# Routing inside the second expert stage, per image, with rows turned by DMA and weights split during attention

## What was changed

The router stage is gone. The weights are loaded and split during the attention, whose large tiles now lie in a buffer that is free then. The expert stage normalises the rows on ScalarE, stores them in DRAM by chunk and loads them back turned by DMA, for the shared experts and for the logits. Each image is routed one chunk ahead of the shared chunk of its number: six matmuls per tile for the logits, then `choose` and `place` on VectorE. Every expert has its own region of 8192 + 512 slots, so a slot is known once the images before it are counted; the end of each region alone is filled with zeros. When all eight images are placed, `list_chunks` lists expert and first row of each routed chunk and the place of each token's results. Expert numbers are loaded into registers by groups of chunks instead of twice a chunk.

```diff
+            for q in range(NCHUNK):
+                sp.wait_ge(s_row, TC * (q + 1))
+                sp.dma_start(xrow[q * CHUNK:(q + 1) * CHUNK].rearrange("(t p) c -> p t c", p=P),
+                             row[:, TC * q % RR:TC * q % RR + TC, :]).then_inc(s_rst, 16)
+                sp.wait_ge(s_rst, 16 * (q + 1))
+                if q > 1:
+                    sp.wait_ge(s_xt[q % 2], 48 * (q // 2))
+                for a, dst in enumerate((xh, xb, xl)):
+                    sp.dma_start_transpose(dst[:, q * CHUNK:(q + 1) * CHUNK].unsqueeze(1),
+                                           xrow[q * CHUNK:(q + 1) * CHUNK, a * P:(a + 1) * P]).then_inc(s_xt[q % 2], 16)
...
+            sp.wait_ge(s_tab, 1)
+            ends = nc.values_load_multi_w_load_instructions(
+                plan.ends[0:1, :], engines=(mybir.EngineType.SP,), min_val=0, max_val=E1 * REGION - CHUNK)[1]
+            for r in ends:
+                sp.dma_start(xs[at(r, CHUNK)].rearrange("(p t) c -> p t c", p=P),
+                             zero.unsqueeze(1).to_broadcast([P, TC, ROW])).then_inc(s_clear, 16)
+            sp.wait_ge(s_clear, 16 * E1)
+            for i, sem in enumerate(s_sc):
+                sp.wait_ge(sem, 32 * (T // RR))
...
             for c in range(XBUF):
-                turned(c, c)
...
+            nc.gpsimd.affine_select(out=lower[:], in_=lower[:], compare_op=ALU.is_gt, fill=0.0, base=0,
+                                    pattern=[[1, P]], channel_multiplier=-1).then_inc(s_set, 1)
             for t in range(T):
+                if t % TI == 0:
+                    pool.wait_ge(s_slot, t // TI + 1)
                 pool.wait_ge(s_row, t + 1)
                 for ab in range(2):
                     nc.gpsimd.indirect_dma_start(
                         out=xs, out_offset=bass.IndirectOffsetOnAxis(ap=plan.slot[ab][:, t:t + 1], axis=0),
                         in_=row[:, t % RR, :], in_offset=None).then_inc(s_sc[t % RR], 16)
+            pool.wait_ge(s_where, 1)
...
+            def logits(g, par, begin=False):
+                for sem in s_xt:
+                    pe.wait_ge(sem, 48 * (g + 1))
+                for j in range(TI):
+                    o, cols = side_logits[par][:, j * NR:(j + 1) * NR], at((g * TI + j) * P, P)
+                    terms = [(x, rs[:, b, s]) for x, b in ((xh, 0), (xl, 0), (xb, 1)) for s in range(2)]
+                    for m, (x, r) in enumerate(terms):
+                        last = nc.tensor.matmul(o, x[:, cols], r, start=(begin and j == 0 and m == 0),
+                                                stop=(m == len(terms) - 1), skip_group_check=True)
+                last.then_inc(s_log, 1)
+            def ranks(g, par, begin=False):
+                pe.wait_ge(s_mask, g + 1)
+                nc.tensor.matmul(side_rank[par][:, 0:TI * E1], lower[:], mask[:].rearrange("p t e -> p (t e)"),
+                                 start=begin, stop=False, skip_group_check=True)
+                for j in range(TI):
+                    n = TI - j
+                    last = nc.tensor.matmul(side_rank[par][:, (j + 1) * E1:], ones[:],
+                                            mask[:, j, :].unsqueeze(1).to_broadcast([P, n, E1]),
+                                            start=False, stop=(j == TI - 1), skip_group_check=True)
+                last.then_inc(s_rank, 1)
...
+                        load_experts(0, 1)
+                    hidden(ahead, experts[0][b.buf + 1 if b.routed else 0])
+                elif ahead is not None:
                     hidden(ahead)
                 down(b)
+                if routes_in(b):
+                    first = isinstance(b.chunk, int) and b.chunk == 0
+                    if b.n == 1:
+                        pe.wait_ge(s_acc, 2 + b.chunk)
+                        logits(b.chunk + AHEAD_ROUTE, 1 - b.par, first)
+                    if b.n == 3:
+                        ranks(b.chunk + AHEAD_ROUTE, 1 - b.par, first)
...
+            logits(0, 0, True)
+            pe.wait_ge(s_set, 3)
             for n in range(2):
                 hidden(Hidden(0, 0, 0, n, n, n))
-            walk_hidden(pe, step)
+            ranks(0, 0, True)
+            walk_hidden(pe, step, load_experts)
...
+            def rows(t, slots, js, scattered=None):
+                for j in js:
+                    if not isinstance(t, int) or t + j >= XR:
+                        act.wait_ge(s_row, t + j - XR + 1)
+                    nc.scalar.activation(xd[:, j % XR, :], X[:, at(t + j), :].rearrange("p o c -> p (o c)"), ACT.Identity,
+                                         bias=plan.nbias[:, at(t + j)], scale=plan.rstd[:, at(t + j)]).then_inc(s_xd, 1)
+                for j in js:
+                    act.wait_ge(s_xd, t + j + 1)
+                    if scattered is not None:
+                        act.wait_ge(s_sc[slots + j], scattered)
+                    nc.scalar.activation(row[:, slots + j, 0:C], xd[:, j % XR, :], ACT.Copy).then_inc(s_rhi, 1)
+            def exp(g):
+                act.wait_ge(s_sub, g + 1)
+                nc.scalar.activation(ex[:], prob[:, :, 0:NR], ACT.Exp, scale=1 / RSCALE).then_inc(s_exp, 1)
...
-                if b.phase == 0:
-                    for j in rows_at(b, b.n):
-                        row_hi(b, j)
+                if rows_in(b):
...
+            def choose(g, par):
+                pc = Count(dve, s_plan)
+                pc.n = g * (CHOOSE + PLACE)
+                dve.wait_ge(s_log, g + 1)
+                lg = side_logits[par].rearrange("p (t e) -> p t e", e=NR)
+                pc.link(v.tensor_reduce(red[:], lg[:, :, 0:E1], AX.X, ALU.max))
+                pc.link(v.tensor_tensor(prob[:, :, 0:E1], lg[:, :, 0:E1], bc(red[:], E1), ALU.subtract))
+                v.tensor_scalar(prob[:, :, E1], lg[:, :, E1], -1.0, sgb[:, 0:1], ALU.mult, ALU.subtract)
+                for j in range(TI):
+                    last = v.max(top[:, j, :], prob[:, j, 0:E1])
+                pc.link(last)
+                pc.link(v.tensor_copy(top[:, :, 2:8], fill[:].to_broadcast([P, TI, NFILL])))
+                dve.sem_inc(s_sub, 1)
+                for j in range(TI):
+                    last = v.match_replace(rest[:, j, 0:NR + NFILL], top[:, j, :], prob[:, j, 0:NR + NFILL], 1.0)
+                pc.link(last)
+                v.tensor_scalar(mask[:], rest[:, :, 0:E1], 0.0, None, ALU.is_gt).then_inc(s_mask, 1)
...
+            def place(g, par):
+                pc = Count(dve, s_plan)
+                pc.n = g * (CHOOSE + PLACE) + CHOOSE
+                tiles = at(g * TI, TI)
...
+                pc.link(v.tensor_tensor(red[:], red[:], om[:], ALU.mult))
+                pc.link(v.tensor_tensor(comb[:], comb[:], bc(red[:], E1), ALU.mult))
+                dve.wait_ge(s_rank, g + 1)
+                rank = side_rank[par][:, 0:TI * E1].rearrange("p (t e) -> p t e", e=E1)
+                pc.link(v.tensor_tensor(run[:], rank, base[:].to_broadcast([P, TI, E1]), ALU.add))
...
+                pc.link(v.tensor_tensor(sel[:], comb[:], sel[:], ALU.subtract))
+                pc.link(v.tensor_reduce(plan.gate[1][:, tiles], sel[:], AX.X, ALU.add))
+                pc.link(v.tensor_tensor(both[:], both[:], big[:], ALU.subtract))
+                v.tensor_scalar(plan.slot[0][:, tiles], big[:], 1.0, None, ALU.subtract)
+                v.tensor_scalar(plan.slot[1][:, tiles], both[:], 1.0, None, ALU.subtract).then_inc(s_slot, 1)
...
+            def list_chunks():
+                dve.wait_ge(s_slot, NIMG)
+                lc = Count(dve, s_ch)
+                lc.n = ch.n
...
+                lc.link(v.tensor_reduce(local[:], over[:], AX.X, ALU.add))
+                lc.link(v.tensor_tensor(local[:], count[:, :, 0], local[:], ALU.subtract))
+                lc.link(v.tensor_scalar(local[:], local[:], float(CHUNK), None, ALU.mult))
+                lc.link(v.tensor_scalar(plan.expert[:], owner[:], float(C), None, ALU.mult))
+                lc.link(v.scalar_tensor_tensor(out=plan.rows[:], in0=owner[:], scalar=float(REGION), in1=local[:],
...
+                each = [P, T, E1]
+                for ab in range(2):
+                    lc.link(v.tensor_scalar(rank1[:, :, 0], plan.slot[ab][:], 1.0, None, ALU.add))
+                    lc.link(v.tensor_tensor(moved[:], base0[:].to_broadcast(each), rank1[:].to_broadcast(each), ALU.is_le))
+                    lc.link(v.tensor_tensor(moved[:], moved[:], move[:].to_broadcast(each), ALU.mult))
+                    lc.link(v.tensor_reduce(shifted[:], moved[:], AX.X, ALU.add))
+                    lc.link(v.tensor_tensor(plan.result[ab][:], rank1[:, :, 0], shifted[:], ALU.add))
...
-                    if b.n > 0:
-                        for j in rows_at(b, b.n - 1):
-                            row_low(b, j)
-                    for j in rows_at(b, b.n):
-                        normalise(b, j)
...
+                    if b.chunk == PHASE_A - 1 and b.n == 0:
+                        list_chunks()
```

(170 more changed lines are left out.)

347 lines of the change are left out of this document (98 added, 249 removed).

## What the kernel has to compute

```python
def _L1_ffn_ref(x, router_w, w_gate, w_up, w_down, ws_gate, ws_up, ws_down, sg_w, sg_b):
    E, H, HS, TOPK_ROUTED = 8, 192, 768, 2
    probs = jax.nn.softmax(x @ router_w, axis=-1)
    gates, idx = jax.lax.top_k(probs, TOPK_ROUTED)
    gates = gates / jnp.sum(gates, axis=-1, keepdims=True)
    dense_g = jnp.sum(jax.nn.one_hot(idx, n_exp, dtype=x.dtype) * gates[..., None], axis=-2)
    g = jax.nn.silu(jnp.einsum('bsd,edh->bseh', x, w_gate))
    u = jnp.einsum('bsd,edh->bseh', x, w_up)
    expert_out = jnp.einsum('bseh,ehd->bsed', g * u, w_down)
    routed = jnp.einsum('bse,bsed->bsd', dense_g, expert_out)
    shared = jax.nn.silu(x @ ws_gate) * (x @ ws_up) @ ws_down
    alpha = jax.nn.sigmoid(x @ sg_w + sg_b)
    return alpha * shared + (1.0 - alpha) * routed
...
t = t + _L1_ffn_ref(_ln_t(t), ...)
```

## Where the time went without the edit

| | us |
|---|---|
| median of 3 runs | 3220.13 (3206.36 to 3234.22) |
| the profiled execution, and its span | 3220.21, 3218.5 |
| attention | 2154.5 to 2402 |
| router stage | 2403.2 to 2532 |
| first matmul of the expert stage | 2532.2 |
| TensorE, VectorE, ScalarE, GpSimd busy in the span | 2442.5, 2047.3, 1270.4, 994.0 |

### Profiler output for the unedited kernel

One profiled execution on the slowest core, in us unless ns is written; L12 is line 12 of the kernel. 1 busy time (PEld: TensorE's weight loads), 2 busy tenths in 40 slices (PEclk: granted clock), 3 DMA queues, 4 the chain that ended last, 5 costly groups with the idle time before them and its releaser, 6 DMA issues. The chain is left out here.

```text
span 3218.5 us, 54182 instructions
## 1 busy us (share of the span) xinstructions
PE 2442.5 (76%) x16492; PEld 1714.6 (53%) x16493; DVE 2047.3 (64%) x5257; ACT 1270.4 (39%) x3021; POOL 994.0 (31%) x921
## 2 busy tenths in 40 slices
PE   5636666667666617599999999989977477999687
PEld 4535545545445515376777777756665244555344
DVE  7776666757657679566666666664569644544355
ACT  2323333334434333355555555543323133455122
POOL 2066665666666444000000000000015266000554
PEclk8858777777878765699999999987775688999798
DMA  7677776677777502444343344344002011454232
GB/s 233 193 242 247 238 235 226 228 246 237 241 235 246 194 4 69 69 92 85 86 80 91 77 85 85 79 121 140 0 11 76 23 63 63 114 139 129 79 91 75
DMA packets 264286, 423.90 MB, mean 132 GB/s; under 512 B 85383, under 2 KB 185160, under 8 KB 264202
## 3 DMA queue, kind: packets, MB, share of 16 engines
q0 software_dynamic: 58368, 251.71, 24.1%
q1 hardware_dynamic: 205850, 171.37, 21.5%
HBM read 332.22 MB, written 75.44 MB: 127 GB/s over the span
## 5 line engine op out<-in xcount | busy, mean ns | idle before, releaser
L529 DVE SCALAR_TENSOR_TENSOR dfm_samp<-dfm_gath,dfm_wt,dfm_samp 128x192 f32<-128x192 f32 x1728 | 613.4, 414 | 325.8 <-ACT dfm_samp L551 259.2
L504 POOL DMA_INDIRECT dfm_gath<-corner_table,dfm_idx x576 | 596.0, 1035 | 488.9 <-DVE dfm_samp L529 181.6
L626 PE MATMUL dfm_y<-dfm_wconv,dfm_sampT 128*128 128x192 f32 (+1 forms) x1792 | 435.4, 384 | 99.6 <-issue 77.3
L1166 DVE TENSOR_TENSOR ffn_hf<-ffn_hf,ffn_coef 128x512 f32<-128x512 f32 x387 | 267.5, 691 | 299.0 <-ACT ffn_hf L1130 270.4
L626 PEld LDWEIGHTS dfm_y<-dfm_wconv,dfm_sampT 128*128 128x128 f32 (+1 forms) x1792 | 349.6, 224 | 147.7 <-issue 120.2
L1107 PE MATMUL ffn_out<-w_dh,ffn_hh 128*128 128x192 f16 x1536 | 378.8, 247 | 7.1 <-DVE ffn_hl L1170 3.9
L1130 ACT ACTIVATE ffn_hf<-ffn_up 128x512 f32<-128x512 f32 x387 | 231.2, 598 | 376.2 <-PE ffn_up L1086 376.2
L1107 PE MATMUL ffn_out<-w_dh,ffn_hl 128*128 128x192 f16 x1536 | 378.2, 246 | 0.0
L1107 PE MATMUL ffn_out<-w_dl,ffn_hh 128*128 128x192 f16 x1536 | 378.2, 246 | 0.0
L614 PE MATMUL dfm_t<-all_ident,dfm_samp 128*128 128x128 f32 (+1 forms) x896 | 172.2, 320 | 251.5 <-DVE dfm_samp L529 169.8
L559 ACT ACTIVATE dfm_sampT<-dfm_t 128x512 f32<-128x512 f32 (+1 forms) x256 | 127.9, 520 | 574.2 <-remote 404.8
(11 more groups left out here) (440 smaller groups left out, 5551.4 us busy)
## 6 DMA issues: line engine op xcount, KB each, us to landing
ffn_coef<-comb_by_expert SPq DMA_DIRECT2D x272, 256.0 KB, 5.7
corner_table<-all_y SPq DMA_DIRECT2D x32, 768.0 KB, 6.9
slot_rows<-att_zero_row SPq DMA_DIRECT2D x3, 4992.0 KB, 32.9
slot_out<-moe_y SPq DMA_DIRECT2D x39, 384.0 KB
dfm_gath<-corner_table,dfm_idx POOLq DMA_INDIRECT x576
all_x<-in_x SPq DMA_DIRECT2D x8, 768.0 KB, 7.9
out<-all_x SPq DMA_DIRECT2D x16, 384.0 KB
route_piece<-in_w SPq DMA_DIRECT2D x10, 384.0 KB, 3.3
```

The costliest lines, as they stand in the source:

```text
L504: nc.gpsimd.indirect_dma_start(out=gath[:, t % 2, n, :], out_offset=None, in_=table, in_offset=bass.IndirectOffsetOnAxis(ap=idx[:, t, n:n ...
L529: last = nc.vector.scalar_tensor_tensor(out=s, in0=gath[:, u, n, c * C:(c + 1) * C], scalar=wt[:, u, n, c:c + 1], in1=s, op0=ALU.mult, op1 ...
L626: last = nc.tensor.matmul(ps_y[u][:, 0:C], sampT[0:rows(m), u, m * P:(m + 1) * P], wconv[0:rows(m), m, :], start=(m == 0), stop=(m == CONV ...
L1166: v.tensor_tensor(hf[:, n % HB], hf[:, n % HB], c, ALU.mult).then_inc(s_hf, 1)
```

## Measured

The kernel now needs 0.91% more time.

The changed kernel takes 3242.62 us (median of 13 runs, 3209.39 to 3275.55) against 3210.01 us of the kernel before beside it: a ratio of 1.0091 (95% interval 1.0054 to 1.0128). It is slower by about 29 us, where 57 us less had been forecast. (The ratio leaves out the slowest run of the changed kernel, 3275.55 us, which was in a slower state of the core.) The profiled execution took 3236.57 us, with a span of 3234.8 us.

What follows compares the result with a forecast made beforehand. From about 2155 to 2760 us it took TensorE (attention), VectorE (router stage) and the TensorE-ScalarE-VectorE block chain (first shared chunks) as bounds; 129 - 38 - 21 - 8 - 5 = 57 us faster gave 3163 us, range 3120 to 3210.

Steps and rivals of the forecast that it cites:

- The router stage gone, 129 us: Whole router stage, 2403 to 2532 us, leaves the path: 129 us saved; TensorE turns its tiles, VectorE alone routes at the end.
- A new head of 38 us: Start of the expert stage: statistics, rows, store, turns and 48 logit matmuls (about 8 us) add 38 us in all.
- 5 us for splitting weights beside the attention: Attention: some 60 us of GpSimd splitting slows VectorE beside it, but TensorE bounds that stage, so 5 us added.
- 21 us for routing seven images beside the shared chunks: First shared chunks: 48 matmuls per image partly fill TensorE's idle time; 3 us charged per chunk, 21 us added.
- a denser stream would raise it above 0.79: Opposite case: a denser TensorE stream raises the granted clock above 0.79, giving about 3130 us.
- Turned rows that come late: Shared chunks: next image's turned rows land after TensorE asks for its logits; 15 to 20 us per chunk, 3240 us.
- 8 us for listing the chunks: Before the routed chunks: listing the chunks and moving the slots blocks VectorE once, 8 us net added.
- Routed chunks stay: Routed chunks, like the last shared chunks, were to keep their time; nothing charged in the sum.

## Looking back

### Why the prediction was wrong

The main cause: the routing was taken out of a stage of 129 us of its own and put into the first eight shared chunks, where TensorE, whose program is in order, pays for it. These chunks grew from 228.2 to 344.0 us. With the routing of seven of the eight images left out they took 271.9 us, so 72.1 us are the routing itself. The prediction had it disappear almost wholly in idle time and charged 21 us.

Point by point, against the sum 129 - 38 - 21 - 8 - 5 = 57 us faster:

- The router stage gone, 129 us: right.
- A new head of 38 us: it took 28.5. (The items named for it add up to 42.) The 48 logits of the first image ran in 1.4 us, where 8 had been taken. The 8 came from the durations of single matmuls in the router stage, 175 to 219 ns; matmuls overlap, and 48 of 168 ns each took 1.42 us here, or 3.36 us at the lower clock.
- 5 us for splitting weights beside the attention: 5.7 in this pair of profiles. VectorE was busy 137.6 us there before and 153.7 after, with the same 436 instructions, while TensorE's 226 us hardly moved. The closeness of the two numbers is partly luck: the stage moves by more than that from profile to profile, from 248 to some 257 us with the code of the kernel before and from 254 to 270 us with that of the changed one. At the same clock of 0.76 the difference is 6 to 9 us. "SBUF — State Buffer" of the Trainium skill, section "Who interferes with whom", has VectorE and GpSimd contend for a shared port pair, in some forms of instruction; the trace agrees in that 24 normalising instructions took 650 ns in the mean beside GpSimd's split, and 374 ns without it.
- 21 us for routing seven images beside the shared chunks, 3 us each: this is the step that failed. It measured 72.1 us, 10.3 us each. The argument was that 48 matmuls of 4 to 6 us fall partly into TensorE's idle time of ten us in forty. That idle time was not free. With the scatters taken away in the kernel before, TensorE is busy 153.4 of 155.7 us in these chunks: it had stood idle because it was held up beside the scatters. And routing brings waits into TensorE's program that the forecast did not have. They are plainest in the two kernels without scatters, where nothing else is in the way: TensorE is busy 38.5 us longer (21.9 us of it logits and ranks, the rest the same products at a granted clock of 0.87 for 0.99), waits 5.5 us for the masks and 15.6 us before the down products that follow VectorE's placing, some 60 us together. How the 72.1 us are divided with the scatter beside them was not measured; with 40 of the 48 logit matmuls of each image left out, the stretch was 22 us shorter. The granted clock was 0.77, against 0.82 without the routing; that a denser stream would raise it above 0.79 did not happen.
- Turned rows that come late, named as the strongest way to a slower kernel, at 15 to 20 us per chunk: the mechanism is there, and its size is 2.8 to 6.2 us before the logits of six images, 22.3 us in all. Alone it would not have turned the sign. This way was given as 3240 us, and 3242.6 us were measured, but that is luck: seven stalls of 15 to 20 us would have given more than 3240 by its own figures, and they are not what made the kernel slow.
- 8 us for listing the chunks: this stood for VectorE alone. The handover to the routed chunks costs TensorE 27 us (9.35 us while VectorE lists, 17.60 us until the first rows have come). In between, SyncE loads eight region ends into registers (2730.0 to 2738.5 us), fills eight region ends with zeros (from 2739.90), loads the rows of the first chunks (2752.8) and only then starts to fetch (2755.51); TensorE's first routed product started at 2761.06. The first of these steps is slow because SyncE too is held up beside the last scatter: without scatters 3.2 us pass from the list to the first fill and not 10.0, and the second wait is 9.4 us and not 17.6.
- "Routed chunks stay": they took 15.2 us more. TensorE was idle for 23.1 of 229.7 us, before the change for 18.2 of 214.5; the other 10.3 us are more busy time, at a clock of 0.93 for 1.00. With the expert numbers loaded singly again the stage took 205.0 us, with 5.1 us idle and the clock at 0.99, and the kernel 1.0014 of the kernel before (0.9979 to 1.0050) instead of 1.0091. The load of five values at once leaves TensorE idle once in every four chunks, seven times for 2.6 to 2.7 us and once for 1.9, 20.7 us in all. "DMA: Bandwidth & Descriptors" of the Trainium skill, section "Latency and other measured facts", puts the floor of a `tensor_load` at about 600 ns. The trace does not bear this out and decides: the single loads took 302 ns in the median and 296 at the least, and a load of five values 1.37 us, with five register operations of 0.15 us behind it. This was in the diff and left unpriced.

So the account of the profiles is 5.7 - 100.5 + 115.8 + 15.2 + 0.4 = +36.6 us, and the timed difference 29 us. Of the 115.8 us, 72.1 are the routing, by the run that left it out; the other 43.7 are, in that run's profile, 19.0 us of waiting for late rows and 23 us at the handover, with under 2 us left over. The forecast missed the profiles by 93.6 us: 51.1 for the routing above its 21, 35.7 for late rows and handover above the 8, 15.2 in the routed chunks, and 9.5 the other way for the head, with 1.1 in small ones. The routing alone would have left the kernel some 6 us faster; what the sum had at nothing made it slower.

A first theory after the result fell too: that 48 short matmuls in a row starve TensorE of instructions. Dealt out in pieces of 18 or of 24 they took as long (first shared chunks 349.9 and 347.0 us). The slow places follow GpSimd's scatters: without the scatters there are none, and that stretch is 86.9 us shorter. But without scatters the kernel before is also 72.5 us shorter, so they explain 14.4 us of the growth.

### What to carry to other kernels

Idle time of an in-order engine is free for more work only if one knows what it waits for; take the suspected holder away in the kernel before, and see whether the idle time goes with it. Look, too, at what the added work will wait for itself: each result that another engine must hand back to an in-order engine is a place where it can stand. Price each handover between stages through the queue that performs it (register loads, fills, the last transfer, the first fetch) and not only through the engine that computes the list. A load of five register values at once (1.37 us, and TensorE idle for 2.65) can cost more than single ones (0.30 us each) spread over the chunks. The mean duration of a pipelined matmul is not the time that one more of them takes.

### What the runs showed of the hardware

- A run of indirect DMAs issued by GpSimd each 1.28 us holds up TensorE: from 7 to 14 us after the first to 2 to 4 us after the start of the last, its instructions start at multiples of 0.7 us, long and short matmuls alike. Leaving the scatters out gave 72.5 us in the kernel before and 86.9 us in the changed one, in stretches of 228 and 344 us, and raised the granted clock there from 0.85 to 0.99 and from 0.77 to 0.87. Through what the hold-up comes, no run here shows.
- SyncE was held up in the same way: eight region ends took it 8.5 us beside a scatter, with single register instructions of up to 0.69 and 0.71 us, and 2.8 us (0.15 and 0.02 us each) in the run without scatters.
- A DMA that turns 512 rows of 128 float16 values occupies its issuing queue for 1.26 us in the median of 48 (1.13 to 2.10).
- Loading one expert number into a register of TensorE's queue took 0.30 us in the median of 78; one load of five took 1.37 us.
